# Half units, a maximum row per batch and new instruction lists in a decoder layer kernel

**Profiler page.** How to read it: one execution, slowest core, us unless ns; L and a number is a source line. 1 busy time by engine, 2 the same in 40 slices (tenths; PEclk the granted TensorE clock), 3 DMA queues, 4 the chain that set the end, 5 groups by cost and what they waited for, 6 DMA issues and landing times.

```text
span 129.3 us, 3808 instructions; the slowest of 8 cores (125.5 to 129.3 us)
## 1 busy us (share of the span) xinstructions
PE 110.4 (85%) x1444; PEld 81.9 (63%) x1444; DVE 94.1 (73%) x235; ACT 69.7 (54%) x116; POOL 34.9 (27%) x47
## 2 busy tenths in 40 slices
PE   1779999899999669776569999999999979899940
PEld 1679657686668446453426557666667758699930
DVE  4527935889558698899797768899876625859981
ACT  3015456966998666140146523686599996352200
POOL 8105703800000335011063001000022026558641
PEclk9999888889999999999855559999999999999998
DMA  4998279335899200332001022100000000000022
GB/s 69 198 299 301 87 195 379 121 108 167 215 332 201 82 0 16 93 116 82 25 21 37 0 85 95 50 5 2 5 2 8 5 0 0 5 3 5 3 63 63
DMA packets 9156, 11.45 MB, mean 89 GB/s; under 512 B 3154, under 2 KB 7218, under 8 KB 8882
## 3 DMA queue, kind: packets, MB, share of 16 engines
q1 hardware_dynamic: 8850, 10.53, 26.9%
q10 hardware_dynamic: 288, 0.67, 2.7%
HBM read 6.63 MB, written 0.41 MB: 54 GB/s over the span
## 4 chain that ended last, share of the span: by engine, by line
PE 42%; DMA 17%; DVE 13%; issue 7%; SPq 7%; ACT 6%; POOL 4%; POOLq 1%; ACTq 0%; DVEq 0%
PE psum L1037 19%; PE psum L1154 8%; DMA x_sb<-in_x 8%; PE psum L1140 5%; PE psum L1112 5%; DMA xT_sb<-in_xT 5%; DMA qst_c<-qx_parts 4%; SPq L369 3%; SPq L365 3%; DVE nmax_c L768 2%; PE psum L1183 2%; DVE nmax_s L762 1%; POOL arena L481 1%; DMA qst_c<-mrow_c 1%; ACT qx L585 1%
## 5 line engine op out<-in xcount | busy, mean ns | idle before, releaser
L768 DVE TENSOR_REDUCE nmax_c<-psum 100x2 f32<-100x722 f32 x32 | 28.1, 903 | 5.5 <-PE psum L1112 5.5
L553 ACT ACTIVATE prob<-psum 128x800 f32<-128x800 f32 (+2 forms) x32 | 26.0, 837 | 8.4 <-PE psum L1140 7.8
L1154 PE MATMUL psum<-prob,v_c 128*32 128x100 f32 (+1 forms) x384 | 14.5, 279 | 0.9 <-ACT prob L553 0.9
L1112 PE MATMUL psum<-kst_c,qst_c 64*100 64x361 f16 x64 | 12.4, 406 | 3.3 <-DMA qst_c<-qx_parts 2.3
L1154 PEld LDWEIGHTS psum<-prob,v_c 128*32 128x32 f32 (+1 forms) x384 | 9.0, 119 | 4.2 <-issue 1.8
L1140 PE MATMUL psum<-qst_c,kst_c 64*128 64x100 f16 (+1 forms) x192 | 9.5, 228 | 1.2 <-DMA qst_c<-mrow_c 1.0
L762 DVE TENSOR_REDUCE nmax_s<-psum 100x8 f32<-100x800 f32 x8 | 7.7, 988 | 3.8 <-PE psum L1102 3.8
L1140 PEld LDWEIGHTS psum<-qst_c,kst_c 64*128 64x128 f16 (+1 forms) x192 | 6.8, 118 | 4.9 <-DVE nmax_c L768 2.3
L481 POOL TENSOR_TENSOR arena<-hid,arena 128x400 f16<-128x400 f32 x7 | 6.6, 947 | 11.9 <-ACT hid L617 7.2
L1112 PEld LDWEIGHTS psum<-kst_c,qst_c 64*100 64x100 f16 x64 | 4.5, 137 | 8.3 <-DVE nmax_c L768 4.1
L1037 PE MATMUL psum<-wv_c_parts,ctx_parts 128*128 128x256 f16 (+1 forms) x72 | 9.2, 286 | 0.0
(11 more groups left out here) (144 smaller groups left out, 228.6 us busy)
## 6 DMA issues: line engine op xcount, KB each, us to landing
kst_c<-kx_parts SPq DMA_DIRECT2D x12, 180.5 KB, 3.4
ctx_sb<-in_ctxT SPq DMA_DIRECT2D x4, 361.0 KB, 6.9
w_raw<-in_w_up SPq DMA_DIRECT2D x1, 1024.0 KB, 7.7
w_raw<-in_w_down SPq DMA_DIRECT2D x1, 1024.0 KB, 8.3
arena<-k_parts SPq DMA_DIRECT2D x6, 100.0 KB, 3.8
arena<-q_parts SPq DMA_DIRECT2D x6, 100.0 KB, 3.6
qst_c<-qx_parts SPq DMA_DIRECT2D x12, 50.0 KB, 1.9
xT_sb<-in_xT ACTq DMA_DIRECT2D x1, 400.0 KB, 5.9
```

The source lines that it names most:

```text
L553: act.activation(prob[n % PRING][0:keys, :, :], pair(f"{step}_scores", b, u)[0:keys, :, 0:QUAD * TOK], ACT.Exp)\
L768: dve.tensor_reduce(nmax_c[b][:, :, j], pair("cross_max", b, j)[0:TOK, :, 0:CTX], AX.X, ALU.max, negate=True)\
L1112: last = pe.matmul(dst[0:TOK, e, 0:CTX], qst_c[b][of_side(e), j * TOK:(j + 1) * TOK], kst_c[b % KBUFS][of_side(e), j * CTX:(j + 1) * CTX], ...
L1154: last = pe.matmul(attn_of(step, b)[rows, quad, 0:TOK], v_of(8 * half + 2 * quad + e), prob[n % PRING][0:keys, e, m * TOK:(m + 1) * TOK], ...
```

**Timings so far.**

| | before |
|---|---|
| median time | 130.92 us (130.90 to 130.93, 2 runs) |
| profiled execution | 131.09 us, span of the slowest core 129.3 us |
| TensorE / VectorE / ScalarE / GpSimd busy in the span | 110.4 / 94.1 / 69.7 / 34.9 us |
| 0 to 30 us | TensorE 25.27, VectorE 19.29, ScalarE 15.51, granted clock 0.91 |
| 30 to 54 us | TensorE 21.19, VectorE 18.94, ScalarE 17.00, clock 1.00 |
| 54 to 86 us | TensorE 27.27, VectorE 26.73, ScalarE 12.64, clock 0.79 (0.5 from 65 to 78 us) |
| 86 to 99 us | TensorE 13.00, VectorE 10.45, ScalarE 10.46, clock 1.00 |
| 99 to 111 us | TensorE 10.88, VectorE 5.95, ScalarE 9.87, clock 1.00; table loads of ScalarE begin at 101.16, 103.37 and 105.52 us |
| 111 to 129.3 us | TensorE 12.82, VectorE 12.78, ScalarE 4.22, clock 0.98 |

**Task.**

```python
x = _layernorm(x + _L0_attn_ref(x, Wq, Wk, Wv, Wo))                                # 16 heads of 16, 100 tokens, width 256
x = _layernorm(x + _L0_xattn_ref(x, ctx_1024, ctx_1024, mask_BxS2_bf1, ...))       # 361 context rows, biases bq bk bv bo
x = _layernorm(x + _L0_ffn_ref(x, w_up, w_down))                                   # width 1024
...
out = out.transpose(0, 2, 1, 3).reshape(B, L, D_MODEL)
return out @ Wo.T + bo                       # _L0_xattn_ref, after softmax(q k / 4) v with v = ctx @ Wv.T + bv
...
def _ternary_linear(x, w):
    alpha = jnp.mean(jnp.abs(w))
    w_q = jnp.sign(w) * (jnp.abs(w) > 0.5 * alpha)
    rms = jnp.sqrt(jnp.sum(x * x, axis=-1, keepdims=True)) / jnp.sqrt(jnp.asarray(d, x.dtype))
    return jnp.einsum('bsd,fd->bsf', x / (rms + EPS), w_q)
h = jax.nn.gelu(_ternary_linear(x, w_up), approximate=False)
return _ternary_linear(h, w_down)
```

**Change tried.** Products over the context (k_ctx, v_ctx), v_self, gram and down become two units each, each of its own place in the list; k_ctx and v_ctx take one bank each and not a pair. The self maxima get a row and a DMA per batch and not one for two. The value bias is added to the columns of the normalised output, and bias_out with its two tables goes. The memset of ones is VectorE's first unit, WARM_UP goes from 6 to 11, and the zeros of the self queries and the ones of the self values are set by GpSimd. All lists are new: the second pair's projections and queries go first, the ternary passes go from VectorE to GpSimd (two instructions each), h_hi and kx_hi stand in part on VectorE, and three self batches go ahead of the fourth. Waits that an earlier unit of the same step and batch has made are left out.

```diff
-WARM_UP = 6
+WARM_UP = 11
...
+q_self.1 q_self.0 k_self.1 k_self.0 any_keys v_self.1.0 v_self.0.0 v_self.1.1 v_self.0.1 k_ctx.1.1 self_max.2.1
+self_max.2.0 k_ctx.0.1 k_ctx.1.0 self_max.0.0 self_max.0.1 k_ctx.0.0 v_ctx.1.1 self_max_row.2 self_max.1.0
+self_max.1.1 v_ctx.0.1 self_max.3.0 self_max_row.0 v_ctx.0.0 self_max_row.1 self_max.3.1 v_ctx.1.0 self_scores.0.0
+self_scores.0.1 v_ctx.2.1 w_sum.0 self_scores.1.0 self_values.0.0 self_scores.1.1 self_values.0.1 self_scores.2.0
+self_values.1.0 self_scores.2.1 self_turn.0 self_values.2.0 self_values.1.1 self_values.2.1 self_max_row.3
+self_norm_turn.0 self_turn.1 self_turn.2 self_out.0 v_ctx.2.0 self_norm_turn.1 k_ctx.2.0 self_norm_turn.2 x1_turn.0
+self_out.1 q_cross.0 self_out.2 k_ctx.3.0 k_ctx.2.1 k_ctx.3.1 w_sum.1 x1_turn.1 cross_max.0.2 cross_max.0.3
+self_scores.3.0 q_cross.1 cross_max.0.1 cross_max.0.7 self_values.3.0 self_scores.3.1 cross_max.0.5 cross_max.0.0
...
+cross_values.2.2 cross_turn.1 cross_values.2.3 cross_scores.2.5 cross_values.2.4 cross_norm_turn.1 cross_max_row.3
+ffn_in.0 cross_values.2.5 cross_out.1 up.0.0 cross_turn.2 cross_scores.3.0 up.0.1 cross_norm_turn.2 cross_scores.3.1
+cross_values.3.0 cross_scores.3.2 cross_out.2 cross_scores.3.3 cross_values.3.1 cross_scores.3.4 cross_values.3.2
+ffn_in.1 cross_values.3.3 cross_scores.3.5 cross_values.3.4 up.1.0 cross_values.3.5 up.1.1 ffn_in.2 cross_turn.3
+down.0.0 gram.0.0 cross_norm_turn.3 gram.0.1 gram.1.0 cross_out.3 gram.1.1 up.2.0 up.2.1 down.0.1 down.1.0 ffn_in.3
+down.1.1 gram.2.0 up.3.1 gram.2.1 up.3.0 down.2.0 down.2.1 gram.3.0 gram.3.1 down.3.0 down.3.1
...
-cross_attn_copy.1 cross_exp.2.1 cross_exp.2.2 cross_oT.1 cross_exp.2.3 cross_exp.2.4 cross_exp.2.5 cross_exp.3.0
-cross_exp.3.1 cross_exp.3.2 xnT_hi.0 cross_exp.3.4 cross_exp.3.3 h_hi.0.0 gelu.0.0 cross_exp.3.5 gelu.0.1 h_hi.0.1
-h_hi.1.0 cross_oT.3 gelu.1.0 h_hi.1.1 xnT_hi.2 gelu.1.1 gelu.2.0 gelu.2.1 h_hi.2.0 h_hi.2.1 gelu.3.0 h_hi.3.0 gelu.3.1
...
+load.xT load.wk_c w_hi.wk_c k_hi.1 w_hi.wv_c k_hi.0 ctx_hi.0 v_copy.0 ident_half kx_32.1.1 kx_hi.1.1 kx_32.0.1
+kx_hi.0.1 kx_32.1.0 kx_hi.1.0 kx_32.0.0 kx_hi.0.0 vc_copy.1.1 wsign.0 wabs.0 self_exp.0.0 self_exp.0.1 self_exp.1.0
+self_exp.1.1 self_exp.2.0 self_exp.2.1 self_attn_copy.1 self_attn_copy.2 self_oT.0 vc_copy.2.0 ctx_hi.3 kx_32.2.0
+wsign.1 qx_32.0 wabs.1 kx_32.2.1 kx_32.3.0 kx_32.3.1 self_exp.3.0 qx_32.1 qx_hi.1 self_exp.3.1 self_attn_copy.3
...
+cross_exp.2.4 vc_copy.3.0 cross_exp.2.5 gelu.0.0 cross_exp.3.0 h_hi.0.0 cross_exp.3.1 gelu.0.1 cross_exp.3.2
+cross_exp.3.3 cross_exp.3.4 xnT_hi.1 cross_exp.3.5 cross_attn_copy.3 gelu.1.0 xnT_hi.2 gelu.1.1 h_hi.1.1 gelu.2.0
+gelu.2.1 h_hi.2.0 h_hi.2.1 xnT_hi.3 gelu.3.1 gelu.3.0 h_hi.3.0 h_hi.3.1
 """
...
+ones_set spare qset.1 qset.2 qset.0 consts_set mask_prep q_hi.1 q_lo.1 q_hi.0 w_lo.wk_c q_lo.0 k_lo.1 ctx_hi.1
+ctx_lo.1 qset.3 query_table k_lo.0 w_lo.wv_c v_copy.1 smax_red.2.1 smax_red.2.0 srow_hi.2 srow_lo.2 smax_red.0.0
+smax_red.0.1 srow_hi.0 srow_lo.0 srow_copy.2 smax_red.1.0 smax_red.1.1 srow_copy.0 srow_hi.1 srow_lo.1 smax_red.3.0
+srow_copy.1 ctx_hi.2 smax_red.3.1 vc_copy.0.1 vc_copy.1.0 vc_copy.0.0 kx_lo.1 srow_hi.3 w_thr.0 vc_copy.2.1
+self_attn_copy.0 self_recip.0 srow_lo.3 self_o_norm.0 self_recip.1 self_recip.2 self_o_norm.1 self_resid.0
...
+stack_ones.3 stack_ones.0 init_ident vc_ones.1 qset_s vc_ones.0 stack_ones.1 vc_ones.2 stack_ones.2 vs_ones ctx_lo.0
+ctx_lo.2 tern.0.1 kx_lo.0 self_pow.0 ctx_lo.3 qx_lo.0 self_pow.1 self_pow.2 kx_lo.3 qx_lo.1 tern.1.3 kx_lo.2 qx_lo.2
+tern.0.0 tern.1.2 self_pow.3 qx_lo.3 x2_base.1 x2_base.0 tern.1.1 tern.0.3 tern.1.0 cross_pow.0 tern.0.2 cross_pow.1
+h_lo.0.0 cross_pow.2 h_lo.1.0 h_lo.1.1 hroot.0 cross_pow.3 hroot.1 hroot.2 ffn_pow.1 ffn_pow.0 hroot.3 ffn_pow.2
+ffn_pow.3
 """
...
-load.mask load.wq_s load.wk_c load.ctx1 load.wv_s load.bk load.ctx0 load.wv_c k_stack.0.0 k_stack.0.1 q_stack.0.0
-q_stack.0.1 k_stack.0.2 q_stack.0.2 load.w_up q_stack.1.1 q_stack.1.0 k_stack.1.0 q_stack.1.2 k_stack.1.2 k_stack.1.1
-load.ctx2 mask_dma.0 load.bq k_cstack.0.0 srow_dma.0 load.ctx3 load.bv k_cstack.0.1 load.w_down load.wo_c mask_dma.1
-load.wo_s k_cstack.1.1 load.x k_cstack.1.0 load.bo k_cstack.0.2 srow_dma.1 load.wq_c q_cstack.0.0 q_cstack.0.1
-q_cstack.0.2 k_cstack.2.0 k_cstack.2.1 k_cstack.1.2 q_cstack.1.2 k_cstack.2.2 q_cstack.1.1 q_cstack.1.0 crow_dma.0
...
+load.wq_s load.mask load.wk_s load.ctx1 load.wv_s load.wv_c load.ctx0 load.bq load.bk q_stack.1.1 q_stack.1.2
+q_stack.1.0 q_stack.0.1 k_stack.1.1 k_stack.1.0 k_stack.1.2 k_stack.0.1 q_stack.0.0 q_stack.0.2 k_stack.0.0
+k_stack.0.2 load.w_up load.ctx2 mask_dma.0 srow_dma.2 load.ctx3 srow_dma.0 load.wo_s srow_dma.1 load.x load.w_down
+load.wq_c k_cstack.0.0 k_cstack.0.1 mask_dma.1 k_cstack.0.2 srow_dma.3 mask_dma.2 k_cstack.1.1 k_cstack.1.0
+k_cstack.1.2 q_cstack.0.0 q_cstack.0.1 q_cstack.0.2 k_cstack.2.0 q_cstack.1.1 load.bo q_cstack.1.0 q_cstack.1.2
+crow_dma.0 q_cstack.2.0 q_cstack.2.2 k_cstack.2.2 load.bv load.wo_c k_cstack.2.1 q_cstack.2.1 crow_dma.1 mask_dma.3
+k_cstack.3.2 k_cstack.3.1 k_cstack.3.0 q_cstack.3.1 q_cstack.3.2 q_cstack.3.0 crow_dma.2 crow_dma.3 store.0 store.1
...
-        nmax_s = bufs("nmax_s", 2, [TOK, SIDES, PAIRS, JOINT], F32)
+        nmax_s = bufs("nmax_s", BATCH, [TOK, SIDES, PAIRS], F32)
...
+            def srow_dma(b, _):
+                p, i = divmod(b, JOINT)
+                sp.wait_ge(*after("srow_copy", b))
+                sp.dma_start(qst_s[p][MAX_ROW::32].rearrange("r (j i n) -> r j i n", i=JOINT, n=TOK)[:, :, i, :],
+                             mrow_s[b][:, :]).then_inc(self_max_stacked[b], 16)
...
+            def qset_s(_, __):
+                pool.memset(q_self_rows, 0.0).then_inc(made["query_zeros_set"], 1)
+
+            def vs_ones(_, __):
+                pool.memset(v_s[:, :, :, HD:2 * HD], 1.0).then_inc(made["self_values_set"], 1)
...
+            def tern(k, part):
+                cols = quant_cols(part)
+                pool.wait_ge(*after("w_thr", k))
+                pool.tensor_scalar(w_raw[k][:, cols], w_raw[k][:, cols], w_thr_sb[:, k:k + 1], None, ALU.is_gt).then_inc(made["parts_over"], 1)
+                pool.wait_ge(made["parts_over"], nth(POOL_ORDER, "tern", k, part))
+                pool.tensor_tensor(w_quant[k][:, cols], w_raw[k][:, cols], w_sign[k][:, cols], ALU.mult).then_inc(done["pool", "tern"], 1)
...
+            def keys_out(b, h, dst, step):
+                if step == "kx_32":
+                    act.wait_ge(loaded["bk_loaded"], 16)
+                act.wait_ge(*after("k_ctx", b, h))
+                act.activation(dst[:, h, :], bank("k_ctx", b, h)[:, 0:CTX], ACT.Identity, scale=1.0 / W_SCALE, bias=bk_sb[:, h:h + 1])\
+                   .then_inc(done["act", step], 1)
...
+                src = halves(bank(f"{step}_norm_turn", b))
+                if step == "self":
+                    last = act.activation(oT[slot_of(step, b)][:], src, ACT.Copy)
+                else:
+                    act.wait_ge(loaded["bv_loaded"], 16)
+                    for h in range(HALVES):
+                        last = act.activation(oT[slot_of(step, b)][:, h, :], src[:, h, :], ACT.Identity, bias=bv_sb[:, h:h + 1])
+                last.then_inc(done["act", f"{step}_oT"], 1)
...
+                    last = dve.tensor_tensor(oT[slot_of(step, b)][:], src, bv_sb[:, :, None].to_broadcast([128, HALVES, TOK]), ALU.add)
...
+            def h_hi(b, i):
+                dve.wait_ge(*after(*[u for u in SCORES if u[0] == "self_scores"][-1]))
+                dve.wait_ge(*after("gelu", b, i))
+                dve.tensor_copy(h_parts[b][:, ff_half(i), 0, :], hid[b % 2 * 2 + i][:]).then_inc(done["dve", "h_hi"], 1)
...
-            def k_ctx(b, _):
-                dst = start_pair("k_ctx", b)
+            def k_ctx(b, h):
+                dst = start_bank("k_ctx", b, h)
                 pe.wait_ge(*after("w_lo", "wk_c"))
                 pe.wait_ge(*after("ctx_lo", b))
-                for h in range(HALVES):
-                    last = sum_products(dst[:, h, 0:CTX], [(w_parts["wk_c"][:, i, k, h * 128:(h + 1) * 128], ctx_parts[b % 2][:, n, k, :])
-                                                           for k in range(HALVES) for i, n in PART_TERMS])
-                last.then_inc(done["pe", "k_ctx"], 1)
-
-            def v_ctx(b, _):
...
-            def bias_out(_, __):
-                dst = start_bank("bias_out")
-                pe.wait_ge(*after("bv_rep"))
-                project_out(dst, "bias_out", "wo_c", bv_cols)
...
+            def sum_halves(step, b, i, dst, pairs):
+
+                if i == 0:
+                    freed((step, b, 0))
+                pe.wait_ge(*after("h_lo", b, i))
+                for n, (stationary, moving) in enumerate(pairs):
+                    last = pe.matmul(dst, stationary, moving, start=(i == 0 and n == 0), stop=(i == 1 and n == len(pairs) - 1))
+                last.then_inc(done["pe", step], 1)
+
+            def gram(b, i):
```

(110 more changed lines are left out.)

243 lines of the change are left out of this document (109 added, 134 removed).

**Effect.** New time over old: 1.115, so slower.

| | before | after |
|---|---|---|
| median time | 130.92 us | 147.45 us (144.59 to 148.25, 11 runs) |
| ratio of the undisturbed runs | | 1.115, 95% interval 1.107 to 1.122 |
| span of the slowest core in the profile | 129.3 us | 145.0 us |
| TensorE / VectorE / ScalarE / GpSimd busy | 110.4 / 94.1 / 69.7 / 34.9 us | 117.0 / 99.7 / 71.6 / 58.8 us |

The kernel is 11.5% slower. TensorE, VectorE and ScalarE are busy 2 to 7 us longer, GpSimd 24 us, mostly for the ternary passes. The larger part of the loss is waiting, so it has to be found by landmarks.

What follows compares the result with a forecast made beforehand. No one engine was taken to bound the kernel (TensorE busy 85%, VectorE 73%), so stages were priced separately: 130.9 - 0.4 + 0.8 - 2 - 1.5 + 2 - 1 = 128.8 us, 8 in 10 between 124.8 and 132.8.

Steps and rivals of the forecast that it cites:

- The opening: Start of the kernel: token columns issued first gain 0.4 us; later feed-forward weights and their ScalarE passes cost 0.8 us.
- the two terms that it did count: Opening: first projection about 0.4 us earlier; feed-forward weights behind twelve row transfers, their passes before the first self exponential, 0.8 us.
- The table loads: Tail: seven exponential/gelu switches, 5.1 us more, less about 1.2 us of passes to VectorE, some within waits; charged 2 us.
- The half units of the last products: Tail: half units of gram and down may give 1 us.
- a lead of 3 us: Self attention: first cross maximum, at 54.50 before, starts about 3 us earlier; 32 reductions of 903 ns keep most of it.
- the earlier transfer of x: Self attention: x issued ahead of a 1 MB and a 256 KB load, freeing about 2 us at the first residual.
- the passes gone from VectorE: Self attention: eight ternary passes of 0.74 us leave VectorE; with the bias product leaving TensorE, 1.5 us gained for both.
- The strongest way to the other side: Whole kernel: all table loads on the path, GpSimd's two-instruction ternary passes eat the lead; 134 us; slower by over 2% 0.12.
- such a shift: Half-clock stretch from 65 to 78 us may move or vanish, by 1 to 3 us, widening the range.

Runs made afterwards that it cites:

- the early gelus together: The kernel after with gelu.0.0, h_hi.0.0 and gelu.0.1 together ahead of cross_exp.3.0 on ScalarE's list; core median 135.9 us.
- the gelus together and the copies later: The kernel after with gelu.0.0, h_hi.0.0, gelu.0.1 ahead of cross_exp.3.0 and VectorE's three qset copies behind the low parts; core median 133.9 us, ratio to before 1.081.

**Why the prediction was wrong.**

The kernel was forecast at 128.8 us, between 124.8 and 132.8, and took 147.45. Two causes make the whole loss, each about half. By the median span of single cores (those of dies with an undisturbed clock), the kernel after takes 141.1 us. With GpSimd's run of memsets in the opening broken up it takes 133.3; with the first batch's feed-forward work besides moved behind the last exponential it takes 127.2, and the kernel before 127.1. The first of these figures was taken on another occasion, so the 7.8 us may be off by one or two. In the profiles the third batch's last exponential of cross attention ends at 95.9 us before, at 98.0 after and at 91.1 with the memsets broken up, a gain of about 7; from there to the end of the core are 32.9 us before, 42.4 after and 35.2 with the feed-forward work moved, a gain of 7.2.

**The opening: priced at plus 0.4 us, worth 7.8.** The forecast counted the earlier transfer of the token columns and the later weights, and never asked what the memsets that moved to GpSimd do to VectorE beside them. With the memsets out of the way the two terms that it did count came to less than nothing: the first self exponential began at 29.3 us and not at 30.0 as before. The new list has seven memsets without a gap from 4.02 to 12.20 us: two of them were VectorE's before, and five stood on GpSimd already, but the first of these at 12.80 us. Three copies of VectorE between SBUF tensors that start at 4.49 end at 13.59, one of them after 8.14 us, where 0.57 is usual. With the copies moved away, a pass over 8 partitions took 4.85 us in their place and ended with the memsets. With the memsets moved away and VectorE's list untouched, the three copies took 3.69 us, ending 1.40 us behind the one memset left; the first part of the self queries came at 9.2 us and not at 15.7, and the first self exponential at 29.3 and not at 36.3. The Trainium skill, page "SBUF — State Buffer", section "Who interferes with whom", says that VectorE in a two-port mode and GpSimd share a port pair as an exclusive lock, that copy and tensor_scalar can be in such a mode, and that the loser is blocked for the winner's whole instruction. The trace agrees that the pass is blocked, and goes further: the copy that came second waited 8.14 us, for all seven memsets of an unbroken run, on seven of the eight cores, and 7.24 us, for six of them, on the eighth, and not for one of 0.74 or 1.30 us. In which mode the copies ran no trace here shows.

The trace of the kernel before had shown it. These are pairs of rows of its timeline:

```profile
14.16 1.30 POOL L437 MEMSET kst_c<- 128x1444 f32 x1
...
14.80 1.08 DVE L666 COPY qst_c<-spare_col 128x800 f16<-128x800 f16 x1
...
45.10 1.29 POOL L437 MEMSET kst_c<- 128x1444 f32 x1
...
45.18 1.36 DVE L916 TENSOR_SCALAR x_sb<-x_sb,mv_self,power_self 100x256 f32<-100x256 f32 x1 [0.45 <-POOL power_self L471]
```

The same copy takes 0.57 us and the same scaling 0.41 us where GpSimd rests. Both last until the memset has ended (15.46 and 46.39) and a little beyond. A reader who had set these rows beside the new lists, where three copies stand ahead of the queries and face seven memsets of 8 us in all, would have asked whether they last to the end of the run.

**The table loads: charged with 2 us, worth 6.** The count was right (seven loads, four more than before, 1.28 us each), and so was the mechanism. The size was off. The forecast let most of the loads fall into waits for the last maximum row. That held for the first: with no gelu there at all, the last batch's first exponential still waits 3.4 us. But the exponentials behind it, five of the last batch, are a chain: a product waits for a bank that an exponential frees, the exponential stands behind a load, a gelu and another load, and TensorE's rows show waits of 0.97, 1.03 and 2.98 us for it. From the end of the third batch's exponentials to the end of the fourth's the kernel before took 9.0 us and the kernel after 17.6. With the memsets broken up and the three early gelus together it took 14.3, and the median core fell by 3.3 us. With the gelus and their products behind the last exponential it took 10.1, and the median core fell by 6.1. So about half went with four loads. The rest went with two more loads, with ScalarE's waits for the feed-forward products (1.57 and 0.64 us in its rows) and with 1.4 us of lowered clock, as the stretch with the gelus together took 12.9 us on cores at full clock; the loads and the waits were not separated. The Trainium skill, page "ScalarE: Activation LUTs", section "What ACT_TABLE_LOAD costs", gives about 1283 ns for a load and about 1380 ns for a drain, 2.66 us for a switch. The load agrees (1.28 us); the drain is not to be seen here: a gelu ends at 105.65 us, the load takes from 105.67 to 106.95, and the exponential starts at 106.97.

**The half units of the last products: credited with 1 us.** The gain did not show. From the last exponential to the end of the core are 23.9 us before, 24.8 after, and 23.7 with the early gelus together.

**Self attention: a lead of 3 us was forecast at the first cross maximum, and most of it to the end.** It was there once the opening was mended: 52.4 us with the memsets apart and 53.1 with both causes removed, against 55.4 before (59.3 in the kernel after). How much of it the earlier transfer of x gave and how much the passes gone from VectorE was not separated, and 0.7 us of it was there already at the first self exponential. With both causes removed the lead was kept up to the third batch's last exponential, 91.8 us against 95.9. It went in the tail, which took 35.2 us where the kernel before took 32.9: the last reduction now ends 1.8 us ahead of the third batch's last exponential and not 4.3, so the last maximum row comes late and the last batch's first exponential waits 3.4 us for it. At the end of the core 1.7 us were left in the profiles (127.0 against 128.7), and nothing in the medians over all executions (127.2 against 127.1; ratio 1.007, interval 0.995 to 1.019).

**The strongest way to the other side** was named with both engines right and one reason wrong: all table loads on the path, and GpSimd in the way through the ternary passes, 134 us. The loads were on the path. The ternary passes were not the trouble: with them on GpSimd, and the two places mended, nothing is lost. It was GpSimd's memsets, and the time was 147.45 us, not 134.

**The half clock.** The forecast gave 1 to 3 us for such a shift in either direction. In the profile after, the granted clock is 0.72 from 111 to 129.3 us, where it was 0.98 before, behind the stretch in which TensorE waited for ScalarE. What that costs can be read from the kernel with the memsets broken up and the early gelus together, in the stretch from the third batch's last exponential to the fourth's: 12.9 us on its two cores at full clock, 14.3 to 14.4 on four at 0.88, 15.4 and 15.5 on two at 0.78, with ScalarE busy 9.2 to 9.3 us in each. In the opening, every core of the kernel after has 7 to 10 us at half clock between 11 and 25 us; with the memsets broken up, the six cores with a mean clock above 0.9 have none before 36. The kernel before has 12 to 15 us of it there, between 12 and 34 us, so it is not what put the kernel after behind the kernel before. Some of what each edit gave back came by way of the clock. How much of the whole loss is clock was not separated by a run; cores of one execution of the kernel after range from 136.5 us at a mean clock of 0.919 to 145.0 at 0.876.

**What to carry to other kernels.**

When work moves to another engine, do not price it by its own duration alone: look in the trace for the neighbour's rows that overlap such work and are longer than their usual time, and count how many of them the new order puts side by side. Here an unbroken run of seven memsets on GpSimd held whichever pass of VectorE came first in it: a copy of 0.57 us for 8.14 us, a pass over 8 partitions of 0.34 us for 4.85.

Count table loads per alternation, then ask of each whether the exponential behind it is one that TensorE waits for; where it is, the load and the wait for the other function's input are both on the path, and it is cheaper to finish one function's chain first.

**What the runs showed of the hardware.**

A blocked VectorE pass can be kept out across many back-to-back GpSimd instructions: it waited 8.14 us across seven memsets on seven of the eight cores of the kernel after, and on the eighth it came in ahead of the seventh, which then took 1.38 us and not 0.95. In the four kernels with this run of memsets it came in there on 9 of 32 cores, and never earlier. On one core of the kernel after, where a GpSimd subtraction of 1.55 us began at 12.98 while the third copy was still to come, the three copies took 10.47 us.

Every kernel with the new lists has a pause of TensorE in the middle of the self value products, of 2.2 to 4.4 us over the cores of the kernel after, that the profile puts down to no wait (with the gelus together and the copies later, on four of eight cores only); the kernel before has none of over 1 us from 25 to 60 us on any core. The row of one core:

```profile
44.98 1.37 PE L1204 MATMUL psum<-prob,v_s 100*32 100x100 f32 x25 [3.41 <-issue]
```

In that pause the DMA engines are still busy with loads issued before it, 1.0 MB of w_down and 256 KB of wq_c among them, and the one packet of the instruction queue in it took 2.4% of 16 engines over 3.5 us, 1.3 us. That TensorE waited for its own instructions behind the weights is a guess from this; no run tested it.
